# Row maxima of the even heads from stacked 128-row tiles, and score matmuls widened from 65 to 128 rows

## The edit

The `max` jobs of the even head read the stacked tiles `qa[0]` and `ka[0]`, 128 rows, as those of the odd head did; only the eight jobs ahead of the first pair still read `q_hi` and `k_hi`. The stacked tiles of the next pair are awaited at its first job, and its eight jobs, which were spread 1, 2, 2, 2, 1 over steps 24 to 28, stand 2, 2, 2, 2 in steps 25 to 28. The second score matmul reads all 128 rows of `kb` and `qb`: GpSimd clears rows 64 to 127 of these tiles once at the start and then sets row 64 of `kb` to ones, which VectorE did before.

```diff
-    24: [mx(0, 0, 0, 1)], 25: [mx(0, 0, 1, 1), mx(0, 0, 2, 1)], 26: [mx(0, 0, 3, 1), mx(0, 0, 4, 1)],
-    27: [mx(0, 0, 5, 1), mx(0, 0, 6, 1)], 28: [mx(0, 0, 7, 1)], 29: [("sum", 2), row(0, 0, 1)],
+    25: [mx(0, 0, 0, 1), mx(0, 0, 1, 1)], 26: [mx(0, 0, 2, 1), mx(0, 0, 3, 1)],
+    27: [mx(0, 0, 4, 1), mx(0, 0, 5, 1)], 28: [mx(0, 0, 6, 1), mx(0, 0, 7, 1)], 29: [("sum", 2), row(0, 0, 1)],
...
-POOL_SETUP, DVE_SETUP = 6, 8
+POOL_SETUP, DVE_SETUP = 6, 6
...
+            pool.wait_ge(pool_setup, POOL_SETUP)
+            for h in range(2):
+                g.memset(kb[h][D:P, :].bitcast(fp32), 0.0).then_inc(pad_done, 1)
+                g.memset(qb[h][D:P, :].bitcast(fp32), 0.0).then_inc(pad_done, 1)
+            pool.wait_ge(pad_done, 4)
+            for h in range(2):
+                g.memset(kb[h][D:D + 1, :].bitcast(fp32), 1.0).then_inc(pad_done, 1)
+            pool.wait_ge(pad_done, 6)
...
+            act.wait_ge(pad_done, 4)
             minus_max_row(("row", 0, 0, 0))
...
-                v.memset(kb[h][D:D + 1, :].bitcast(fp32), 1.0).then_inc(dve_setup, 1)
...
-                t_.matmul(st[:, n % ST], kb[h][0:D + 1, key], qb[h][0:D + 1, qs],
+                t_.matmul(st[:, n % ST], kb[h][:, key], qb[h][:, qs],
                           start=False, stop=True).then_inc(st_done, 1)
...
-                    queries, keys = (hi["q"][0:D, :], hi["k"][0:D, :]) if h == 0 else (qa[h][:], ka[h][:])
-                    if i == 0 and half == 0:
+                    early = (e, h, half) == (0, 0, 0)
+                    queries, keys = (hi["q"][0:D, :], hi["k"][0:D, :]) if early else (qa[h][:], ka[h][:])
+                    if i == 0 and (half == 0 or (e, h) == (0, 0)):
                         for o in "qk":
-                            pe.wait_ge(*((qkhi_done[o], e + 1) if h == 0 else (set_load[h][o], (e + 1) * SET[o])))
+                            pe.wait_ge(*((qkhi_done[o], e + 1) if early else (set_load[h][o], (e + 1) * SET[o])))
...
+            pe.wait_ge(pad_done, 6)
             scores(0, 0)
```

More of the change, by code:

```diff
@@ L287, in build @@
         stats_done = sem("stats_done")
+        pad_done = sem("pad_done")
         gn_dve, gn_pe, gn_pool = sem("gn_dve"), sem("gn_pe"), sem("gn_pool")
```

## The computation

```python
# x: (8, 32, 32, 768) float32; 12 heads of 64; N = 1024 tokens for each image
xn = group_norm(x)                                   # 32 groups
qkv = einsum('bnc,cd->bnd', xn, qkv_w) + qkv_b       # 768 -> 3 x 768
q, k = rope(q), rope(k)
attn = softmax(einsum('bhqd,bhkd->bhqk', q * 64**-0.5, k), axis=-1)
out = einsum('bhqk,bhkd->bhqd', attn, v)
y = x + einsum('bhwc,cd->bhwd', out, proj_w) + proj_b
```

## The kernel as it stood

| | |
|---|---|
| time, median of 3 | 548.13 us (545.14 to 548.31) |
| profiled execution | 552.62 us; span of its slowest core 550.9 us |
| busy: TensorE matmul, weight load | 507.4 us (92%), 372.3 us |
| busy: VectorE, ScalarE, GpSimd | 421.6 us (77%), 349.5 us, 339.3 us |
| chain that ended last | PE 65%, DVE 14%, issue 7%, ACT 6%, DMA 3%, POOL 2% |
| maxima matmuls over 64 rows (L1083) | 96, mean 476 ns |
| maxima reduces (L812) | 192, 125.1 us, mean 683 ns, idle before them 43.5 us |
| granted TensorE clock of the 8 cores | 0.968 to 0.987 |

### Profiler output for the unedited kernel

One profiled execution on the slowest core, in us unless ns is written; L12 is line 12 of the kernel. 1 busy time (PEld: TensorE's weight loads), 2 busy tenths in 40 slices (PEclk: granted clock), 3 DMA queues, 4 the chain that ended last, 5 costly groups with the idle time before them and its releaser, 6 DMA issues.

```text
span 550.9 us, 6935 instructions; the slowest of 8 cores (538.5 to 550.9 us)
## 1 busy us (share of the span) xinstructions
PE 507.4 (92%) x2086; PEld 372.3 (68%) x2086; DVE 421.6 (77%) x627; ACT 349.5 (63%) x606; POOL 339.3 (62%) x185
## 2 busy tenths in 40 slices
PE   0499999899999989999999999899999979999997
PEld 0387567665687756787666877567877646777775
DVE  5674749798877967788877779877888689865666
ACT  0533447678687567769757876787697686554630
POOL 1100039777759877669886588886699986726510
PEclk9999889899999989999999999999999967999999
DMA  8626511231621432422506115324225373300006
GB/s 212 179 71 168 140 52 29 66 66 43 145 62 46 103 78 45 100 67 78 125 20 145 53 35 125 64 58 101 67 57 123 128 173 109 121 21 2 20 11 228
DMA packets 24228, 48.71 MB, mean 88 GB/s; under 512 B 9344, under 2 KB 9344, under 8 KB 24192
## 3 DMA queue, kind: packets, MB, share of 16 engines
q1 hardware_dynamic: 24192, 48.28, 34.4%
HBM read 19.80 MB, written 3.19 MB: 42 GB/s over the span
## 4 chain that ended last, share of the span: by engine, by line
PE 65%; DVE 14%; issue 7%; ACT 6%; DMA 3%; POOL 2%; SPq 1%; ACTq 0%; DVEq 0%; POOLq 0%
PE bx L979 16%; PE by L1083 8%; PE u L1060 6%; PE bx L997 6%; PE u L1054 6%; PE st L1041 6%; PE st L1042 6%; PE st L979 4%; DVE maxes L812 3%; DVE p_lo L791 3%; DVE raw_k L797 3%; DMA att<-xT 2%; PE by L1089 2%; ACT st L595 2%; PE st L997 2%
## 5 line engine op out<-in xcount | busy, mean ns | idle before, releaser
L594 ACT ACTIVATE p_hi<-st 128x512 fp32r<-128x512 f32 x192 | 114.9, 599 | 99.4 <-PE st L1042 97.5
L812 DVE TENSOR_REDUCE maxes<-by 128x1 f32<-128x512 f32 x192 | 125.1, 683 | 43.5 <-PE by L1083 43.0
L791 DVE TENSOR_TENSOR p_lo<-st,p_hi 128x512 fp32r<-128x512 f32 x192 | 130.3, 682 | 20.8 <-ACT st L595 20.0
L515 POOL TENSOR_TENSOR acc<-acc,p_hi 128x1024 f32<-128x1024 f32 x46 | 118.0, 2565 | 36.8 <-ACT p_hi L594 32.4
L595 ACT ACTIVATE st<-st 128x512 f32<-128x512 f32 x192 | 114.6, 597 | 0.0
L512 POOL TENSOR_TENSOR acc<-p_hi 128x1024 f32<-128x1024 f32 x23 | 59.1, 2568 | 51.8 <-ACT p_hi L594 51.8
L1060 PE MATMUL u<-p_lo,vs 128*128 128x512 f32 x192 | 79.5, 414 | 7.8 <-DVE p_lo L791 6.4
L1054 PE MATMUL u<-p_hi,vs 128*128 128x512 f32 x192 | 80.6, 420 | 1.4 <-issue 1.2
L1041 PE MATMUL st<-qa,ka 128*128 128x512 f32 x192 | 77.6, 404 | 2.5 <-ACT qb L632 2.5
L1042 PE MATMUL st<-qb,kb 65*128 65x512 f32 x192 | 77.8, 405 | 0.0
L979 PE MATMUL bx<-xn_hi,w_hi 128*128 128x512 f32 x174 | 72.9, 419 | 0.0
(11 more groups left out here) (209 smaller groups left out, 826.9 us busy)
## 6 DMA issues: line engine op xcount, KB each, us to landing
w_raw<-wqkv SPq DMA_DIRECT2D x16, 384.0 KB, 3.7
ka<-k_hi SPq DMA_DIRECT2D x24, 256.0 KB, 4.6
att<-xT SPq DMA_DIRECT2D x6, 512.0 KB, 10.1
rot<-raw_q SPq DMA_DIRECT2D x48, 64.0 KB, 2.0
qa<-q_hi SPq DMA_DIRECT2D x12, 256.0 KB, 3.0
qb<-q_hi SPq DMA_DIRECT2D x12, 256.0 KB, 3.7
qa<-raw_q SPq DMA_DIRECT2D x12, 256.0 KB, 4.3
kb<-raw_k SPq DMA_DIRECT2D x12, 256.0 KB, 4.4
```

The source lines that it names most:

```text
L515: g.tensor_tensor(acc[:], acc[:], p_hi[:, 2 * r:2 * r + 2], ALU.add).then_inc(acc_done, 1)
L594: a.activation(p_hi[:, k], st[:, n % ST], ACT.Exp, scale=SCALE).then_inc(hi_done, 1)
L791: v.tensor_tensor(p_lo[:, n % (KT // 2)], st[:, n % ST], p_hi[:, i % KT], ALU.subtract).then_inc(lo_done, 1)
L812: v.tensor_reduce(maxes[:, i // 2, i % 2:i % 2 + 1], by[:, bank], AX.X, ALU.max, negate=True).then_inc(y_free[bank], 1)
```

## On the chip

Faster: a run takes 2.9% less time than it did.

| | before | after |
|---|---|---|
| time, median | 547.52 us (545.14 to 548.31) | 531.33 us (529.87 to 531.93) |
| ratio | | 0.9707, 95% interval 0.9669 to 0.9745 |
| spans of the 8 cores in the profiled execution | 538.5 to 550.9 us, mean 542.7 | 523.4 to 528.1 us, mean 525.8 |
| profiled execution's own time | 552.62 us | 529.87 us |

The changed kernel is 2.9% faster, 16.2 us. In some executions of any of these kernels the cores of one die run at a lower granted clock and the time is longer; the times and ratios in this document leave those executions out. The prediction was 538.6 us with a range of 533 to 545 us: the direction was right, the gain was taken at 9.5 us, and the time lies under the range.

A forecast was written before the change was run, and what follows sets the result against it. TensorE was taken as the limit, with VectorE capping the saving: 1.4 us plus 1.1 us in five pairs gave 12.5 us, three quarters kept, 9.5 us, so 538.6 us; range 533 to 545 us.

The forecast's parts named there:

- the spacing around the 64-row matmuls is the price: TensorE, steps with two 64-row maxima matmuls: four score-matmul intervals take 1.32 us, against 0.92 us at 0.23 us each.
- A single costs 0.3 us, a double 0.4 us: 64-row maxima matmuls on TensorE: a group of two costs 0.40 us more than two 128-row matmuls, one alone about 0.3 us.
- Steps 0 to 3 give 1.4 us of 1.6 us in a pair: Steps 0 to 3 of a pair: four groups save 1.6 us, of which 1.4 us was counted given VectorE's cap.
- Steps 24 to 28 give 1.1 us, as VectorE caps steps 27 and 28: Steps 24 to 28: 1.8 us saved, 1.1 us counted; steps 27 and 28, without projection matmuls, end up at VectorE's pace.
- The middle of each pair takes a quarter back: Middle of each pair, at VectorE's and GpSimd's pace, may take some gain back: three quarters of 12.5 us kept, 9.5 us.
- All five pairs gain alike: Whole kernel: 1.4 us for steps 0 to 3 and 1.1 us for steps 24 to 28, counted in five pairs.
- The undiscounted sum of 12.5 us: Steps 0 to 3 and 24 to 28 over five pairs, 12.5 us, before only three quarters was kept.
- Widening from 65 to 128 rows is free: Second score matmul on TensorE: 65 rows last as long as 128 (405 against 404 ns), so widening should be free.
- The danger on the other side, a wait for the stacked tiles in step 25: Step 25: TensorE waits 2 us more in each of five pairs, clock lower, near 551 us; slower by over 1%: 0.04.
- The memsets: Clearing of tile rows on GpSimd at the start: falls into its idle time before 20 us.

## Review

### Why the gain was right in kind and too small in size

The main cause of the 16.2 us is that TensorE no longer changes between matmuls over 64 rows and matmuls over more rows. Each group of 64-row maxima matmuls in a 128-row stream cost 0.40 us, whether it held one or two. With the old tiles, plan and waits, and 65 rows instead of 64, the kernel took 532.37 us, ratio 0.9718, nearly the whole gain; with the odd head's maxima cut to 64 rows too, the stretches that got new groups grew by 0.79 us for two and by 1.57 us for four, and the kernel took 573.23 us. Measured side by side, the whole change gave a ratio of 0.9711 and the maxima alone one of 0.9767: of the 545.7 us measured beside them some 12.7 us come from the maxima and about 3 us from the widened score matmul.

The Trainium skill, "TensorEngine Tiling (Array Packing)", under "Key Properties", says: "Changing tiling mode (not just tile) drains the TensorE", and under "Available Configurations" it lists 64 rows as a mode of its own. The trace agrees: the loads on the way into and out of a group began together with their own matmul, not 0.23 us ahead of it, and four intervals around a group took 0.94 us with 65 rows and 0.92 us with 128, against 1.32 us with 64. The Trainium skill, "TensorE: Matmul & The Clock Gate", in "The mechanism", says that a weight load is pulled ahead of matmuls in flight when it targets a row group that does not conflict or the background weight buffer; its list of what overlaps there says "only when row_grp differs". This trace does not agree with the second: 128-row loads began 0.23 us ahead, under a 128-row matmul. The measurement decides.

Point by point:

- **That the spacing around the 64-row matmuls is the price, and TensorE sets the pace there.** Right. A step with two such matmuls and two projection matmuls went from 2.24 us to 1.84 us.
- **A single costs 0.3 us, a double 0.4 us.** The double was right; the single costs 0.40 us too: with the odd head's maxima over 64 rows, three intervals around a single took 1.09 us where the stream takes 0.69 us. The price is one for the change into 64 rows and back.
- **Steps 0 to 3 give 1.4 us of 1.6 us in a pair.** They gave 1.60 us (11.29 to 9.68).
- **Steps 24 to 28 give 1.1 us, as VectorE caps steps 27 and 28.** This term was mis-sized: they gave 1.76 us, 12.59 to 10.83. Five groups at 0.40 us are 2.0 us, so VectorE kept only 0.24 us of it. The starts of its operations lie 0.60 us apart, a step of two reduces and one subtraction takes it 1.8 us and not 1.85, and 27 and 28 took 1.36 and 1.67 us. That TensorE can run ahead of VectorE there through the two banks is argued, not measured.
- **The middle of each pair takes a quarter back.** This step failed, and with 3 us it is nearly half of the 6.7 us by which the gain was missed. Steps 13 to 23 took 23.06 us before and 23.12 us after, and taken as one stretch 23.32 and 23.16 us: nothing was taken back. A stretch that is bound by other engines starts earlier when the one ahead of it ends earlier; it takes nothing back if its inputs come earlier with it. Only the last pair lost: its steps 0 to 12 took 41.6 us before and 42.5 us after (means over the cores). A DMA and VectorE's splitting hold it there, as shown below; why it lost 1 us and did not just stand still is not shown.
- **All five pairs gain alike.** Not quite: by sums of medians pairs 1 to 4 gained 3.4 us each, the first pair 1.5 us (70.70 to 69.21). Its steps 25 to 28 have no projection matmuls and went only from 6.91 to 6.63 us. The undiscounted sum of 12.5 us is close to the 12.7 us of the maxima by luck: steps 0 to 3 and 24 to 28 were sized 0.9 us too low in a pair, and the first and the last pair gave less than was counted.
- **Widening from 65 to 128 rows is free, as both matmuls last the same (405 and 404 ns).** This step failed too: it brought a gain of 0.5 to 0.7%, measured alone (ratio 0.9931, interval 0.9886 to 0.9975) and on top of the changed maxima (531.07 against 533.85 us). Equal durations tell only that a matmul costs the same; they don't tell what it does to the clock. This is the other large part of the miss, about 3 us. One fall of the clock, on the slowest core of before, in windows of 4 us (busy us of PE, PEld, DVE, ACT and POOL, then the granted clock, DMA share, GB/s):

```profile
194.00:198.00 4.00, 2.34 (x9) 1.20 (x8) 3.52 (x4) 3.95 (x9) 3.78 (x3) 1.00 0.86 183
198.00:202.00 4.00, 4.00 (x12) 3.17 (x11) 2.93 (x6) 1.95 (x4) 3.59 (x2) 0.57 0.10 18
```

  TensorE waited for VectorE in the first window and ran at a mean clock of 0.57 in the second, with 12 matmuls where 4 us hold 17. Its step 24 took 6.12 us instead of 4.53. In the kernels with 65-row scores this followed 21 of 40 such waits, in those with 128-row scores 1 of 16. At the start of the first pair the clock fell on 19 of 40 cores with 65-row scores and on 0 of 24 with 128-row scores; in the kernel before this cost 3 us on cores 2, 3 and 7, which were its three slowest. The time is that of the slowest core, so rare stretches of this kind weigh more than their mean.
- **The danger on the other side, a wait for the stacked tiles in step 25.** It did not come: step 25 took 1.83 us, eight matmuls at 0.23 us, and the moved plan itself was worth nothing (steps 24 to 31: 16.25 us in the old plan with 65-row maxima, 16.33 us in the new one). The memsets cost nothing either: the first pair began at 64.4 us before and at 64.1 us after.

Two pieces of the chain of each kernel, both on core 0, show the last pair's fixed pace (start us, us, what). Before, the pair began at 428.48:

```profile
431.86 4.90 DMA ka<-k_hi
...
438.44 2.85 DVE w_lo L843
```

After, it began at 414.29:

```profile
417.53 4.96 DMA ka<-k_hi
...
424.26 2.84 DVE w_lo L854
```

In both the DMA ends about 8.2 us behind the pair's begin, and VectorE's subtraction begins 10 us behind it; a faster TensorE finds only a longer wait there.

What stays open: the 0.12 us that steps 8 to 12 gain from the widening (0.02 to 0.03 us in each step), why 128 rows keep the clock up, and how the 2.8 us of the widening divide among the places where the clock fell.

### What to carry to other kernels

Look at the distance between starts, not at durations: a 64-row matmul in a 128-row stream cost 0.40 us for each group, and one more row removed it. Count the groups, not the matmuls, and fill contractions up to the row count of their neighbours where the data lies there anyway. Take no general discount for stretches that other engines set; ask whether their inputs come earlier as well, and price the waits and the clock of the slowest core by themselves.

### What the hardware showed that was not expected

- A matmul over 65 rows is loaded ahead like one over 128 rows; one over 64 rows is not. Spacing around a double group: 1.32 us with 64 rows, 0.94 us with 65, 0.92 us with 128.
- The rows of zeros went with a higher clock: it fell behind 21 of 40 long waits with 65-row scores and behind 1 of 16 with 128-row scores, and at the start of the first pair on 19 of 40 cores against 0 of 24. Where it fell, matmuls started 0.42 us apart and not 0.23 us.
